# Attention kernel: maxima scores two units ahead in two and a quarter of four layers

**Profile.** One profiled execution on the slowest core, in us unless ns is written; L12 is line 12 of the kernel. 1 busy time (PEld: TensorE's weight loads), 2 busy tenths in 40 slices (PEclk: granted clock), 3 DMA queues, 4 the chain that ended last, 5 costly groups with the idle time before them and its releaser, 6 DMA issues.

```text
span 1229.3 us, 29206 instructions
## 1 busy us (share of the span) xinstructions
PE 969.2 (79%) x10976; PEld 841.0 (68%) x10976; DVE 756.9 (62%) x2901; ACT 612.0 (50%) x1483; POOL 483.1 (39%) x437
## 2 busy tenths in 40 slices
PE   2675887788788978887768677888888988889976
PEld 1665776677677856675656556777777777778765
DVE  6564655555466856767557546666666766547864
ACT  2263344434466766776645334454453654445543
POOL 2254344433445545555434224233332433433320
PEclk9798899999999988988889889999999999999998
DMA  3974254532445155353464366155264334238771
GB/s 98 232 188 98 75 123 95 124 91 79 81 81 101 31 114 102 95 105 84 89 142 96 99 154 135 51 134 128 64 138 104 75 87 104 71 78 180 175 155 44
DMA packets 117546, 132.21 MB, mean 108 GB/s; under 512 B 15760, under 2 KB 103840, under 8 KB 111648
## 3 DMA queue, kind: packets, MB, share of 16 engines
q1 hardware_dynamic: 85440, 98.73, 35.5%
q10 hardware_dynamic: 31968, 31.61, 10.9%
HBM read 91.76 MB, written 38.54 MB: 106 GB/s over the span
## 4 chain that ended last, share of the span: by engine, by line
PE 51%; DVE 16%; ACT 12%; DMA 8%; issue 6%; POOL 4%; ACTq 1%; SPq 1%; DVEq 0%; POOLq 0%
PE ps_s L737 28%; DMA c_lo<-ct 6%; PE ps_d L938 5%; PE ps_b L909 4%; PE ps_b L911 3%; DVE m_neg L1377 3%; PE ps_s L751 3%; PE ps_a L886 3%; PE ps_b L920 3%; ACT parts L1053 2%; PE ps_d L948 2%; ACT t L1000 2%; ACT t L1069 2%; DVE t L1277 2%; ACT L1074 1%
## 5 line engine op out<-in xcount | busy, mean ns | idle before, releaser
L1154 ACT ACTIVATE probs<-ps_b 128x512 f32<-128x512 f32 x384 | 211.6, 596 | 170.0 <-PE ps_b L911 130.5
L1377 DVE TENSOR_REDUCE m_neg<-ps_a 128x4 f32<-128x512 f32 (+1 forms) x256 | 164.2, 683 | 43.1 <-PE ps_a L886 42.9
L1512 POOL TENSOR_TENSOR parts<-t,parts 128x512 bf16<-128x512 f32 x72 | 82.7, 1148 | 227.4 <-DVE parts L1287 227.4
L909 PE MATMUL ps_b<-stacks 97*128 97x128 bf16 x1024 | 141.4, 228 | 38.2 <-ACT m_rows L1147 38.0
L911 PE MATMUL ps_b<-m_rows,select 128*128 128x128 bf16 x1024 | 140.6, 227 | 0.0
L886 PE MATMUL ps_a<-stacks 97*128 97x128 bf16 (+1 forms) x1280 | 123.8, 236 | 18.1 <-DVE m_neg L1367 14.4
L909 PEld LDWEIGHTS ps_b<-stacks 97*128 97x128 bf16 x1024 | 101.5, 102 | 52.6 <-ACT m_rows L1147 49.0
L938 PE MATMUL ps_d<-probs,values 128*32 128x128 f32 x3072 | 132.0, 293 | 0.0
L1277 DVE SCALAR_TENSOR_TENSOR t<-ps_s,cols_L,parts 128x256 f32<-128x256 f32 (+1 forms) x104 | 45.8, 479 | 104.8 <-ACT parts L1053 104.8
L886 PEld LDWEIGHTS ps_a<-stacks 97*128 97x128 bf16 x1280 | 86.0, 100 | 33.5 <-DVE m_neg L1367 18.2
L911 PEld LDWEIGHTS ps_b<-m_rows,select 128*128 128x128 bf16 x1024 | 104.4, 102 | 0.1
(11 more groups left out here) (180 smaller groups left out, 2899.1 us busy)
## 6 DMA issues: line engine op xcount, KB each, us to landing
q_parts<-parts SPq DMA_DIRECT2D x32, 384.0 KB, 2.9
k_parts<-parts SPq DMA_DIRECT2D x32, 384.0 KB, 2.8
stacks<-q_parts SPq DMA_DIRECT2D x32, 384.0 KB
stacks<-k_parts SPq DMA_DIRECT2D x96, 128.0 KB
stacks<-k_parts SPq DMA_DIRECT2D x32, 384.0 KB
stacks<-q_parts SPq DMA_DIRECT2D x32, 256.0 KB
x_in<-x_after ACTq DMA_DIRECT2D x24, 256.0 KB, 9.2
x_tok<-x_after ACTq DMA_DIRECT2D x24, 256.0 KB, 5.4
```

Of the source, the lines that this page charges most:

```text
L909: nc.tensor.matmul(to, k_stack(i)[0:ROWS, k, (h0 + u) // layer.group, cut], q_stack(i)[0:ROWS, h0 + u, cut], start=True, stop=False)
L1154: nc.scalar.activation(probs[:, (2 * n + f) % 4, :], ps_b[f][:], ACT.Exp, scale=-1.0 if is_masked(n) and f else 1.0).then_inc(*b_out.rise( ...
L1377: nc.vector.tensor_reduce(out=m_neg[:, p, f * (U // 2):(f + 1) * (U // 2)], in_=ps_a[f][:].rearrange("p (h k) -> p h k", h=U // 2), axis=A ...
L1512: nc.gpsimd.tensor_tensor(out=parts[n % 2][0:rows_n, 2, 0:tiles, :], in0=temp(key)[0:rows_n, 0:tiles, :], in1=parts[n % 2][0:rows_n, 1, 0: ...
```

**Timings so far.**

| what | value |
|---|---|
| median of 3 runs | 1232.0 us (1226.35 to 1236.87) |
| the profiled execution | 1231.11 us, span 1229.3 us |
| TensorE (PE) busy | 969.2 us, 79% of the span |
| VectorE (DVE) busy | 756.9 us, 62% |
| ScalarE (ACT) busy | 612.0 us, 50% |
| GpSimd (POOL) busy | 483.1 us, 39% |
| TensorE waiting for `m_rows` before the scores less maxima | 38.0 us in 39 waits |
| TensorE waiting for the division before the turn of the maxima | 31.2 us in 35 waits |
| mean granted TensorE clock, share of full speed | 0.936 |

**Computes.**

```python
def attend(q, k, v, mask):                        # in every layer, per head
    scores = jnp.einsum('bhqd,bhkd->bhqk', q, k) * scale
    attn = jax.nn.softmax(where(mask, scores), axis=-1)
    return jnp.einsum('bhqk,bhkd->bhqd', attn, v)

x = L0(x, ctx)    # 16 heads of 16, layer norm before, MLP of 1024 after
x = L1(x, ctx)    # 32 heads of 8, 8 key heads, a float mask added, layer norm after
x = L2(ctx, x)    # 16 heads of 16, keys are 128 of ctx and 128 of x, MLP of 1024 after
x = L3(x, ctx)    # 16 heads of 16, layer norm of ctx, gated residual
```

**Patch.** In the groups of `AHEAD_ITERS` (all of the first and third layers, two groups of the fourth) the scores for the maxima of a unit are made two units before it instead of one, and its maxima are turned and copied one unit before it. The turn of the outputs of n - 2 comes before these on TensorE, ahead of the scores less maxima of n. The order of the `ps_d` uses follows. In these groups VectorE runs the first side work and the division of n - 2 before the maxima of n + 2. In other groups the order within a unit stays.

```diff
+AHEAD_ITERS = tuple(range(GROUPS)) + tuple(range(2 * GROUPS, 3 * GROUPS + 2))
...
+        def ahead(n):
+            return 2 if n < N and units[n][0] in AHEAD_ITERS else 1
+
+        att_uses = [("MT", 0)] if ahead(0) == 2 else []
         for n in range(N + 2):
-            att_uses += [("MT", n)] if n < N and not is_masked(n) else []
-            att_uses += [("OT", n - 2)] if n >= 2 else []
+            outputs = [("OT", n - 2)] if n >= 2 else []
+            att_uses += [("MT", n)] if n < N and not is_masked(n) and ahead(n) == 1 else []
+            att_uses += outputs if ahead(n) == 2 else []
+            att_uses += [("MT", n + 1)] if n + 1 < N and ahead(n + 1) == 2 else []
+            att_uses += outputs if ahead(n) == 1 else []
             att_uses += [("PV", n - 1)] if 1 <= n <= N else []
...
 TensorE:
+                turn_maxima(0)
+                for f in range(2):
+                    scores_for_maxima(1, f)
                 for n in range(N + 2):
-                    if n < N and not is_masked(n):
+                    if n < N and not is_masked(n) and ahead(n) == 1:
                         turn_maxima(n)
-                    if n + 1 < N:
+                    if n + 1 < N and ahead(n + 1) == 1:
                         for f in range(2):
                             scores_for_maxima(n + 1, f)
+                    for key in beside[n, 0] if n < N else ():
+                        side_step(key)
+                    if n >= 2 and ahead(n) == 2:
+                        turn_outputs(n - 2)
+                    if n + 1 < N and ahead(n + 1) == 2:
+                        turn_maxima(n + 1)
+                    if n + 2 < N and ahead(n + 2) == 2:
+                        for f in range(2):
+                            scores_for_maxima(n + 2, f)
                     if n < N:
-                        for key in beside[n, 0]:
-                            side_step(key)
                         if is_masked(n):
                             turn_scores(n)
                         else:
                             scores_less_maxima(n)
-                    if n >= 2:
+                    if n >= 2 and ahead(n) == 1:
                         turn_outputs(n - 2)
...
 ScalarE (keep_maxima(n): wait for the turned maxima of n, copy them to m_rows):
+                keep_maxima(0)
                 for n in range(N + 1):
-                    if n < N and not is_masked(n):
-                        act.wait_ge(mt_full.sem, mt_full.at(n))
-                        nc.scalar.activation(m_rows[:, n % 2, :], att_bank(("MT", n))[:, 0:64].bitcast(BF16),
-                                             ACT.Copy).then_inc(*mt_out.rise(n))
+                    if n < N and not is_masked(n) and ahead(n) == 1:
+                        keep_maxima(n)
                     if n < N:
                         for key in beside[n, 0]:
                             side_step(key)
+                        if n + 1 < N and ahead(n + 1) == 2:
+                            keep_maxima(n + 1)
...
 VectorE:
-                maxima(0)
+                for n in range(2):
+                    maxima(n)
                 for n in range(N + 2):
...
-                    if n + 1 < N:
+                    if n + 1 < N and ahead(n + 1) == 1:
                         maxima(n + 1)
-                    for h in range(2):
-                        if h == 1 and n >= 2:
-                            divide(n - 2)
-                        for key in beside[n, h] if n < N else ():
-                            side_step(key)
+                    for key in beside[n, 0] if n < N else ():
+                        side_step(key)
+                    if n >= 2:
+                        divide(n - 2)
+                    if n + 2 < N and ahead(n + 2) == 2:
+                        maxima(n + 2)
+                    for key in beside[n, 1] if n < N else ():
+                        side_step(key)
```

More of the change, by code:

```diff
@@ L301, in is_masked @@
             return 0 <= n < N and layer_of(units[n][0]).float_mask
-        att_uses = []
+        def ahead(n):
+            return 2 if n < N and units[n][0] in AHEAD_ITERS else 1
+        att_uses = [("MT", 0)] if ahead(0) == 2 else []
         for n in range(N + 2):
-            att_uses += [("MT", n)] if n < N and not is_masked(n) else []
-            att_uses += [("OT", n - 2)] if n >= 2 else []
+            outputs = [("OT", n - 2)] if n >= 2 else []
[3 more added lines that the diff above has]
+            att_uses += outputs if ahead(n) == 1 else []
             att_uses += [("PV", n - 1)] if 1 <= n <= N else []
@@ L1122, in load_columns, with keep_maxima @@
                             act.dma_start(to, of).then_inc(*g.rise(n))
+                def keep_maxima(n):
+                    act.wait_ge(mt_full.sem, mt_full.at(n))
+                    nc.scalar.activation(m_rows[:, n % 2, :], att_bank(("MT", n))[:, 0:64].bitcast(BF16),
+                                         ACT.Copy).then_inc(*mt_out.rise(n))
                 def maxima_less_scores(n):
```

**Forecast.** TensorE was taken to set the pace where the change acts. Of 60 us idle, 60 - 17 - 10 = 33 us would go, giving 1199 us; predicted 1200 us, range 1176 to 1223 us.

**Effect.** The kernel now needs 2.5% more time.

The changed kernel takes 1261.56 us (1253.12 to 1262.64, 4 runs) against 1230.91 us of the kernel before (1226.35 to 1236.87, 4 runs). The ratio is 1.0248, with a 95% interval of 1.0219 to 1.0277: it is slower by 2.5%.

The account below looks back on a forecast made before the run.

Parts of the forecast that it names:

- the two old waits: TensorE's stops for ScalarE's copy of turned maxima and for the division's bank: 60.0 us idle, both should almost vanish.
- the bank's next user: On TensorE, the next use of the bank the division frees, claimed to come only after the scores; no separate size.
- the division would be early on VectorE: On VectorE, the division moves ahead of the maxima, helping both TensorE stops almost vanish; no separate size.
- the early turn of the outputs: On TensorE, outputs turned before less-maxima scores wait 0.4 to 0.6 us in perhaps a third of 104 units: about 17 us.
- The rival that was priced at 1236 us: Early turning of outputs stalls 0.6 us in 104 units, 62 us, plus later maxima; slower by over 1%: chance 0.07.
- another 10 us: Part of TensorE's saved idle time turns into waits on side chains, normalisation and loads of c_lo: 10 us.

**Why the prediction was wrong.**

The change made the kernel 2.5% slower, 1261.56 us against 1230.91 us, where 1200 us was forecast. The main cause is a new wait. TensorE stands 80.4 us ahead of the weighted values until VectorE has divided the outputs of the unit before and so freed their PSUM bank. With nothing changed in that kernel but the banks (the turned outputs alone in one, the turned maxima and the weighted values in the other), this wait is gone and the kernel takes 1212.51 us, 49 us less. Against the 80.4 us stand 62.4 us of old waits that went; with smaller waits that came, TensorE's idle time grew by 28.2 us (288.3 us against 260.1 us) and its busy time by 2.3 us.

- **That the two old waits would go: right.** The scores less maxima waited 38.0 us in all for the copy of the turned maxima; that wait is gone. The turn of the maxima waited 31.2 us for the division; 6.8 us are left, all in the last groups of the fourth layer, whose order did not change.
- **That the bank's next user comes "only after the scores", late enough to hide the division: wrong, and this is the step that failed.** It was seen who waited for the division before, and not asked who would wait after. Before, the weighted values took the bank that ScalarE's copy of the maxima frees, and the division's bank went to the next unit's turn of maxima, after the weighted values and a second piece of side work. In the new order the turned maxima stand between outputs and weighted values, so with two banks the weighted values get the outputs' bank. In the third layer only 1.4 us of TensorE work lie between the two (888.43 to 889.86 us in one traced unit), and there the division came 3.15 us after the outputs were turned.
- **That the division would be early on VectorE: wrong.** It moved ahead of the maxima, but the first side work of the unit stays ahead of it, and in the third layer that is where projections and MLP parts stand. Over the 40 units of that layer whose place before the division has side work, the division starts 1.83 us on average after the outputs are turned (1.12 us before the change); over the 24 without, 0.83 us (0.51 us). With the outputs turned and divided ahead of this side work the wait fell from 80.4 to 28.4 us (in the third layer from 47.8 to 8.4 us) and the time to 1240.16 us, at the price of 22.8 us of waits of the turned outputs for ScalarE's copy.
- **That the early turn of the outputs would stall on ScalarE's copy for about 17 us: too large, it was 4.9 us.** The rival that was priced at 1236 us rested on this stall; the time came out slower by another wait.
- **That another 10 us would turn into waits on side chains (normalisation, loads of `c_lo`): these two hardly grew,** from 21.8 to 21.9 us and from 27.4 to 28.9 us. A wait for the low parts of the fourth layer's weights came instead, 6.3 us where there was none.
- **The first layer** took 7.3 us less in the trace, but hardly by waits: the new one of 24.4 us stands against 25.5 us that went. Per unit the new wait is about as long as in the third layer (24.4 us in 32 units, 47.8 us in 64). What differs is what went, 25.5 us in 32 units there and 31.2 us (20.8 and 10.4) in the third layer's 64. Most of the first layer's side work stands in the second place of a unit, behind the division; still the division starts about 1.6 us after the outputs are turned, with side work ahead of it or without (0.7 to 0.9 us before), and the reason is not shown. Behind the layer's first exponentials TensorE's busy time fell from 227.16 to 221.12 us and its idle time from 68.8 to 65.6 us, so most of the gain is busy time of one execution. With that layer alone two units ahead the kernel takes 1221.25 us, 0.8% less than before. The third layer lost 32.8 us.
- **The clock**, not in the sum at all. In the third layer the same TensorE work took 318.86 us instead of 311.01 us, at a mean granted clock of 0.93 instead of 0.96, with 24.9 us more of idle time. So about 8 us of that layer's 32.8 us are busy time; that the stalls brought all of it is not shown, as the third layer in its old order, with the first alone two ahead, took 314.06 us at 0.95 with only 60.9 us idle. With the banks changed the clock was 0.95 and the work 315.95 us. In the changed kernel the stretch from 28 to 44 us shows a granted clock of 0.50, one of 4.2 us in the third layer 1.00, and longer ones means between. The Trainium skill (TensorE: Matmul & The Clock Gate, "What's actually happening") says that the gate passes half of the pulses or all of them, so a mean between would be a mix of 1.2 and 2.4 GHz. The stretches at 0.50 and 1.00 agree with it; a mean of 0.174, which one execution without a trace had, lies under both.

The wait could not simply be dropped, though the outputs fill only 128 of the bank's 512 columns in the third layer. The Trainium skill (PSUM — Partial Sum Buffer, "PSUM bank collisions raise a hardware error") says that TensorE writing a bank while VectorE reads the same partitions of it is an error even at other columns; no run here tried that.

What stays open: why the third layer, with the banks changed, still is not faster than before (380.5 us against 376.3 us). Its trace shows TensorE idle there as long as before (64.6 us against 65.3 us) and busy 4.9 us longer. The waits that went (31.2 us at the two old stops, 5.9 us at side work) were made up for by others: 12.3 us for the copy of the maxima, 8.0 us for the maxima's parts and 13.1 us for the low parts of the fourth layer's weights, which VectorE makes behind the maxima of the unit two ahead in the new order. None of these was tried alone.

**What to carry to other kernels.**

When an order changes around a small pool of buffers handed out in turn, write down for every use who holds the buffer before it, in the old order and the new. A wait that goes away frees nothing if the same late reader now stands ahead of a nearer user. A use that is read by an engine with other work in front of it deserves a buffer that the next step of the producer does not need.

**What was not expected of the hardware.**

TensorE's busy time is not fixed by its instructions. The third layer has the same matmuls in every kernel here, of which 3676 to 3682 were recorded:

| kernel | TensorE busy, us | idle, us | granted clock |
|---|---|---|---|
| before | 311.01 | 65.3 | 0.96 |
| first layer alone two ahead | 314.06 | 60.9 | 0.95 |
| changed, outputs in a bank of their own | 315.95 | 64.6 | 0.95 |
| changed | 318.86 | 90.2 | 0.93 |
| changed, outputs divided ahead of the side work | 320.74 | 75.5 | 0.92 |

The windows of the second and the last of these:

```profile
651.00:1026.00 375.00, 314.06 (x3676) 273.37 (x3674) 236.46 (x647) 175.39 (x426) 122.12 (x105) 0.95 0.45 107
```

```profile
653.80:1050.00 396.20, 320.74 (x3682) 285.89 (x3680) 238.55 (x645) 175.25 (x427) 121.25 (x104) 0.92 0.43 100
```

So the clock did not follow the sum of idle time alone. The first two kernels have the same order in this layer, so 3 us of such differences come without any change in it.
